# Interleaving of maximum, score and value products in the attention of a fused convolution and attention kernel

## The edit

TensorE's order per two slots s (even) and s+1 was: scores of s, both maximum products of s, scores of s+1, value products of s-2 and s-1, both maximum products of s+1. It becomes: first maximum product of s, scores of s and s+1, second maximum product of s, value products of s-2, first maximum product of s+1, value products of s-1, second maximum product of s+1. The transposes of a turn stay at the end of a slot in the code, and now come ahead of the value products in an even slot. On VectorE the sampling piece of an odd slot moves from before the reductions of the slot to after them.

```diff
-    def max_chunks(self, pe, slot):
+    def max_chunk(self, pe, slot, which):
 
-        for run, item, t, j in self.chunks(slot):
+        for run, item, t, j in self.chunks(slot)[which:which + 1]:
...
     def tensor(self, pe, slot):
-        if 0 <= slot < self.slots:
-            self.weigh(pe, slot)
         if slot % 2 == 0:
-            self.max_chunks(pe, slot)
+            self.max_chunk(pe, slot, 0)
+            for j in (slot, slot + 1):
+                if 0 <= j < self.slots:
+                    self.weigh(pe, j)
+            self.max_chunk(pe, slot, 1)
             self.turn_shift(pe, slot)
+            if 0 <= slot - 2 < self.slots:
+                self.sum_block(pe, slot - 2)
         else:
-            for j in (slot - 3, slot - 2):
-                if 0 <= j < self.slots:
-                    self.sum_block(pe, j)
-            self.max_chunks(pe, slot)
+            self.max_chunk(pe, slot, 0)
+            if 0 <= slot - 2 < self.slots:
+                self.sum_block(pe, slot - 2)
+            self.max_chunk(pe, slot, 1)
             self.turn_shift(pe, slot)
...
             for slot in at.span():
-                if sa and slot % 2:
-                    sa.vector(dve, min(pieces(slot), upto))
                 at.vector(dve, slot)
-                if sa and slot % 2 == 0:
+                if sa:
                     sa.vector(dve, min(pieces(slot), upto))
```

## The computation

```python
# sampling layer: per pixel, 8 groups x 9 points, bilinear gather of k and v
k_list.append(_flow_warp(k_map[:, sl], off) * mask[:, None])
v_list.append(_flow_warp(v_map[:, sl], off) * mask[:, None])
attn = jnp.einsum('bgpc,bgpkc->bgpk', qh, k)
attn = jax.nn.softmax(attn, axis=-1)
out = jnp.einsum('bgpk,bgpkc->bgpc', attn, v)
...
# attention over the tokens (its 3-wide convolutions for q, k, v come first)
logits = jnp.einsum('bhqd,bhkd->bhqk', q, k) * scale
attn = jax.nn.softmax(logits, axis=-1)
ctx = jnp.einsum('bhqk,bhkd->bhqd', attn, v)
```

## The kernel as it stood

| what | value |
|---|---|
| profiled execution, its own time | 13017.99 us |
| its span | 13016.2 us |
| granted TensorE clock, mean of the span | 0.782 |
| TensorE matmul busy | 8187.8 us (63%) |
| VectorE busy | 6239.4 us (48%) |
| ScalarE busy | 2911.3 us (22%) |
| GpSimd busy | 4787.4 us (37%) |
| maximum products, L1282, x4096: busy, idle before | 1872.1 us, 1760.3 us |
| reductions of the maxima, L1398, x4096: mean of one, idle before | 686 ns, 2871.3 us |
| value products, L1328, x8192: busy, idle before | 2137.8 us, 173.0 us |
| score products, L1315, x4096: busy, idle before | 1429.5 us, 66.2 us |
| a large sampling operation on VectorE (L712, L718, L764): mean | 1351, 1349, 1352 ns |

### One profiled run, no edit

How to read it: one execution, slowest core, us unless ns; L and a number is a source line. 1 busy time by engine, 2 the same in 40 slices (tenths; PEclk the granted TensorE clock), 3 DMA queues, 4 the chain that set the end, 5 groups by cost and what they waited for, 6 DMA issues and landing times. The chain is left out here.

```text
span 13016.2 us, 89689 instructions
## 1 busy us (share of the span) xinstructions
PE 8187.8 (63%) x30870; PEld 4255.3 (33%) x30870; DVE 6239.4 (48%) x9530; ACT 2911.3 (22%) x3741; POOL 4787.4 (37%) x4768
## 2 busy tenths in 40 slices
PE   7733336315663666656676756566566979986595
PEld 3532222112331333323333323233233434433363
DVE  7734344334553555546555544455455646641102
ACT  2100001101220122212222221122122425540121
POOL 1045554575445444444454444444444000000102
PEclk9965557656886788877787877788778989997697
DMA  3654444233323332233233223422322121113313
GB/s 121 214 188 143 147 135 134 92 100 124 93 81 109 114 92 89 81 114 97 85 96 96 80 84 121 133 90 85 121 90 87 42 72 44 50 44 97 114 60 100
DMA packets 659418, 1321.10 MB, mean 101 GB/s; under 512 B 170519, under 2 KB 404908, under 8 KB 641808
## 3 DMA queue, kind: packets, MB, share of 16 engines
q0 software_dynamic: 229632, 631.22, 15.6%
q1 hardware_dynamic: 410960, 609.38, 15.2%
q10 hardware_dynamic: 18432, 75.51, 1.4%
HBM read 1012.82 MB, written 303.22 MB: 101 GB/s over the span
## 5 line engine op out<-in xcount | busy, mean ns | idle before, releaser
L666 POOL DMA_INDIRECT sa_slot<-s_table,sa_rec x4608 | 4596.4, 997 | 5427.2 <-DVE sa_vals L764 2781.4
L1398 DVE TENSOR_REDUCE a_chunk_max<-a_max 128x1 f32<-128x512 f32 x4096 | 2632.5, 686 | 2871.3 <-PE a_max L1282 1079.8
L1351 ACT ACTIVATE a_p<-a_s 128x1024 f32<-128x1024 f32 x2048 | 2088.2, 1024 | 4494.7 <-PE a_s L1315 2374.3
L1282 PE MATMUL a_max<-a_k,a_q 96*128 96x512 f32 x4096 | 1872.1, 517 | 1760.3 <-DVE a_chunk_max L1398 1063.7
L1328 PE MATMUL a_ctx<-a_p,a_v 128*64 128x512 f32 x8192 | 2137.8, 645 | 173.0 <-issue 172.9
L1282 PEld LDWEIGHTS a_max<-a_k,a_q 96*128 96x128 f32 x4096 | 772.8, 206 | 3284.0 <-DVE a_chunk_max L1398 1557.9
L1315 PE MATMUL a_s<-a_q,a_k 98*128 98x512 f32 x4096 | 1429.5, 434 | 66.2 <-ACT a_p L1351 36.8
L823 PE MATMUL sa_sums<-keep_ident,sa_vals 128*128 128x128 f32 x4608 | 792.0, 324 | 891.6 <-DVE sa_vals L764 451.4
L823 PEld LDWEIGHTS sa_sums<-keep_ident,sa_vals 128*128 128x128 f32 x4608 | 687.2, 170 | 1024.7 <-issue 520.8
L1328 PEld LDWEIGHTS a_ctx<-a_p,a_v 128*64 128x64 f32 x8192 | 539.8, 145 | 1242.0 <-issue 1219.1
L1315 PEld LDWEIGHTS a_s<-a_q,a_k 98*128 98x128 f32 x4096 | 776.7, 204 | 223.4 <-ACT a_p L1351 74.9
(11 more groups left out here) (205 smaller groups left out, 5678.0 us busy)
## 6 DMA issues: line engine op xcount, KB each, us to landing
sa_slot<-s_table,sa_rec POOLq DMA_INDIRECT x4608
s_table<-t_rows ACTq DMA_DIRECT2D x64, 1024.0 KB, 7.5
a_q<-s_q SPq DMA_DIRECT2D x160, 384.0 KB
s_part<-a_o SPq DMA_DIRECT2D x160, 256.0 KB, 2.0
t_qwin<-s_dwq SPq DMA_DIRECT2D x64, 512.0 KB
t_kvwin<-s_dwkv SPq DMA_DIRECT2D x64, 386.0 KB
a_o<-s_part SPq DMA_DIRECT2D x96, 256.0 KB, 2.6
a_k<-s_k SPq DMA_DIRECT2D x16, 1536.0 KB, 9.5
```

The source lines that it names most:

```text
L666: pool.indirect_dma_start(out=self.slot[g][:, k, :, :, :].rearrange("p c a n -> p (c a n)"), out_offset=None, in_=self.s["table"][n // TIL ...
L1282: pe.matmul(self.bank(pe, item), self.q[run.n % self.QR][0:3 * HD, t * P:(t + 1) * P], self.k[run.head % self.KR][0:3 * HD, at:at + CHUNK] ...
L1351: act.activation(self.p[slot % P_SLOTS][:, :], self.ps_s[slot % 2], ACT.Exp, scale=float(HD) ** -0.5).then_inc(self.exped, 1)
L1398: dve.tensor_reduce(self.chunk_max[:, t, j:j + 1], self.ps_max[item % n], AX_X, ALU.max).then_inc(self.max_got[item % n], 1)
```

## Measured

Run time went up by 1.2%.

| | median us | runs | ratio to before, 95% interval |
|---|---|---|---|
| kernel before | 13015.07 (12995.03 to 13054.93) | 10 | |
| changed kernel | 13176.81 (13102.8 to 13202.23) | 8 | 1.012, 1.010 to 1.014 |

What follows compares the result with a forecast made beforehand. TensorE, coupled to VectorE through two PSUM banks, was taken to bound the undisturbed attention flow. 13019 - 240 (bank waits) + 120 (run starts) gave about 12900 us, between 12700 and 13100 in 8 of 10 cases.

Steps and rivals of the forecast that it cites:

- the credit for VectorE's new order: Sampling slots: spreading VectorE's two sampling pieces was counted with the product reordering toward one gain, 0.3 us per pair, 240 us.
- the place of the bank waits: Undisturbed attention flow: TensorE's bank waits cost about 0.54 us per pair; 0.3 comes back over 800 sampling pairs, 240 us.
- other side: Sampling ahead of reductions: TensorE waits 2.5 us more at 128 turns, 0.2 us per pair returns; about 13180 us; slower: 0.28.
- A run's first value product will wait longer: Run starts: it waits for VectorE's addition of old context; 0.8 us at 128 with sampling, 0.6 at 32 without; 120 us.
- In the last stage nothing changes: Last stage, 224 pairs, three banks, near TensorE's own work: nothing gained; 0.6 us charged at 32 run starts without sampling.
- The multi-microsecond pauses of VectorE: Sampling slots: pauses where VectorE waits for no engine, 136 us of one 500 us stretch; untouched, may swallow part of the gain.

## Afterwards

### Why the prediction was wrong

The main cause of the measured loss is the half of the change on VectorE: the sampling piece of an odd slot was moved behind that slot's reductions. On one chip, the change of TensorE's order alone took 13053.9 us against 13176.6 of the kernel before (ratio 0.9909), VectorE's order alone 13278.2 (1.0087), and both together 13336.0 (1.0110). VectorE's order thus costs 102 us by itself and 282 us on TensorE's new order, more than TensorE's order gives. TensorE's order gains 123 us only with VectorE's old order; with the new one the whole took 58 us more than VectorE's half alone, a difference not clear of the noise (ratios 1.0077 to 1.0144 and 1.0060 to 1.0114).

Two steps of the forecast failed, the credit for VectorE's new order and the place of the bank waits. For both, the slots of the seven attention stages with sampling are sorted by whether GpSimd was gathering when their exponentiation began. A gather counts for 1.3 us from its start, a stage from its first exponentiation to its last. The kernel before takes 13009 to 13015 us on the chip or chips of the first two lines, 13177 on that of the other three:

| order changed | while gathers ran: slots, us, us each | otherwise: slots, us, us each |
|---|---|---|
| none | 548, 3149, 5.75 | 1052, 2974, 2.83 |
| VectorE's | 535, 3138, 5.86 | 1065, 3104, 2.91 |
| VectorE's | 506, 3136, 6.20 | 1094, 3184, 2.91 |
| TensorE's | 651, 3140, 4.82 | 949, 2918, 3.07 |
| both | 513, 3128, 6.10 | 1087, 3222, 2.96 |

- *Spreading VectorE's two sampling pieces belongs to what helps.* This is the step that failed and turned the sign. The prediction charged it in its sum only at run starts, where a piece may sit ahead of an addition; a loss at every turn stood in its other side alone. In the old order VectorE did four reductions in a row and then both sampling pieces; the new one alternates. Read from the order alone this looks smoother, but it measured slower: with TensorE's new order beside it, TensorE's idle time before maximum products is 275 us longer, VectorE's before the reductions 375 us.
- *Bank waits in the undisturbed flow cost about 0.54 us per pair of slots; 0.3 of it, 240 us in all, comes back.* Not borne out where it was placed. TensorE's order alone gave 123 us, but outside the gathers, where the forecast put the gain, a slot took 3.07 us instead of 2.83, and TensorE idled 0.30 us a slot ahead of its maximum products instead of 0.29. The gain lies in the gathering time, where 651 slots were done instead of 548. The two kernels were traced on different chips, but VectorE's order alone, traced on both, took 2.91 us a slot outside the gathers on either. That something near the forecast size came back is luck.
- *A run's first value product will wait longer, 120 us in all.* Right in mechanism and near in size. The idle time before value products rose from 173 to 311 us, and putting a run's first two blocks together took back 124 us with VectorE's new order and 83 us with its old one. Each half alone lengthens that idle time: to 258 and 265 us with TensorE's order, to 235 and 264 us with VectorE's.
- *In the last stage nothing changes but 0.6 us at each of 32 run starts, 19 us.* Too small. The stage took 34 us more (1015 instead of 981 us from first to last exponentiation), and an undisturbed pair went from 4.05 to 4.27 us. Splitting a block of value products in two had been put at nothing. With the block whole again in every pair, the changed kernel did 234 slots in 500 us of this stage instead of 214.
- *The multi-microsecond pauses of VectorE are untouched by the change.* Not borne out. The waits lie mostly where gathers run: TensorE idled 2.06 us a slot there ahead of its maximum products in the kernel before, 0.29 otherwise. There both halves of the change matter: with TensorE's new order, VectorE's new order lets 138 slots fewer fit into the gathering time (513 instead of 651). They had to be done outside it, where the time grew by 304 us. Outside the gathers a slot took no longer for it (2.96 against 3.07 us). On TensorE's old order the loss isn't so clearly placed: 13 slots fewer in the gathering time and 0.08 us more for each outside it.
- *The other side, about 13180 us, by VectorE's sampling ahead of the reductions.* The time was met (13176.8), and it named the half of the change that is to blame. But it put the loss at run starts and turns, where one block of value products in each first pair gave back only 83 to 124 us, and let TensorE's order give 0.2 us per pair in the undisturbed flow; that its sum came out is luck.

What stays open is why alternating the pieces loses throughput mainly while gathers run, and why TensorE's new order gains it there. No run changed the gathers or the number of banks, so an account by the waits between the engines would be only argued.

### What to carry to other kernels

When a change has two halves on two engines, time each half alone and on one chip with the whole before explaining anything: here one half gained 0.9%, the other lost 0.9%, and together they lost 1.1%. An order that looks more even is not thereby better for an engine that waits on another through two buffers; its price has to be measured where transfers or gathers disturb the flow, since in the undisturbed flow it may be nil. A gain read from a few undisturbed microseconds may not be where the time comes back: here it came back only while gathers ran. Splitting a block of matmuls in two can cost by itself: here, where the block's weights have 64 columns and its neighbours' 128, 0.22 us net per pair of slots.

### What the runs showed of the hardware

In stretches in which GpSimd issues gathers, TensorE, VectorE and ScalarE get less done. No run changed the gathers, so it is not shown that they are the cause. Four stretches of the kernel before, two with and two without gathers (PE, PEld, DVE, ACT, POOL busy with counts; granted clock, DMA share, GB/s):

```profile
6815.70:6845.70 30.00, 9.09 (x30) 4.19 (x28) 4.38 (x6) 1.02 (x1) 22.72 (x24) 0.63 0.34 105
6845.70:6884.60 38.90, 30.50 (x123) 14.82 (x124) 26.58 (x45) 14.53 (x17) 0.00 (x0) 0.85 0.31 83
6906.30:6932.60 26.30, 12.54 (x43) 5.63 (x41) 5.72 (x13) 2.05 (x2) 19.86 (x21) 0.74 0.34 104
6932.60:6964.80 32.20, 25.90 (x96) 13.17 (x96) 22.50 (x42) 12.74 (x17) 0.00 (x0) 0.79 0.04 13
```

These are strong cases; over all sampling stages of the kernel before a slot took 5.75 us while gathers ran and 2.83 us otherwise, by the count described above. In such a stretch an engine starts late though its operand is made:

```profile
6615.81 1.39 PE L1282 MATMUL a_max<-a_k,a_q 96*128 96x512 f32 x2 [3.28 <-DVE a_chunk_max L1398]
...
6620.73 0.69 DVE L1398 TENSOR_REDUCE a_chunk_max<-a_max 128x1 f32<-128x512 f32 x1 [4.38 <-remote]
```

The two maximum products end at 6617.20 by the profile, whose matmul ends are modelled, and the reduction of the first starts at 6620.73, with VectorE idle for 4.38 us. What holds it up is not shown; the share of the DMA engines, 0.34, is about that of the next stretch without gathers, 0.31. A fetch of instructions is not seen there: the trace has no packet of the two instruction queues between 6607 and 6656 us.

The page "GPSIMD Engine Reference" of the Trainium skill, section "Key points", says that GpSimd shares its SBUF interfaces with VectorE and contends with VectorE instructions that have two SBUF inputs. The trace agrees. Of the two sampling operations below, the first has two SBUF inputs and the second one; the gather beside the first took 1.84 us, that beside the second 0.94:

```profile
6599.71 1.35 DVE L712 TENSOR_TENSOR sa_slot<-sa_slot,sa_q 128x1152 f32<-128x1152 f32 x1
...
6600.03 1.84 POOL L666 DMA_INDIRECT sa_slot<-s_table,sa_rec  x1 [0.30 <-issue]
...
6604.04 1.34 DVE L718 TENSOR_REDUCE sa_dots<-sa_slot 128x36 f32<-128x1152 f32 x1
...
6604.67 0.94 POOL L666 DMA_INDIRECT sa_slot<-s_table,sa_rec  x1 [0.30 <-issue]
```

Of the 4608 gathers of the kernel before, 357 took over 1.1 us, and 354 of these ran beside one of the two large sampling operations with two inputs (L712, L764). The 857 that ran beside large reductions alone (L718, L1398) took 0.95 us in the mean and none over 0.96. VectorE's operations didn't get longer: L712 took 1351 ns beside a gather and 1349 without one. So this explains some long gathers, not the late starts above.

Chips differ by as much as the change makes: the same kernel before took 13009 us on one and 13177 and 13185 us on two others, 1.3% more. With VectorE's order alone, traced on the first two, a slot outside the gathers took 2.91 us on both, and one in the gathering time 5.86 and 6.20 us.
